# Two unread matmuls between two score units of the attention slots, and five in place of three ahead of them

### Which function is being tuned?

```python
# first sublayer: causal attention, 16 heads of size 8
k = _layernorm(jnp.einsum('bte,fe->btf', x, Wk).reshape(B, T, 16, 8), kln_g, kln_b) * E ** (-0.25)
q = _layernorm(jnp.einsum('bte,fe->btf', x, Wq).reshape(B, T, 16, 8), qln_g, qln_b) * E ** (-0.25)
v = jnp.einsum('bte,fe->btf', x, Wv).reshape(B, T, 16, 8)
dot = jnp.where(causal, -jnp.inf, jnp.einsum('bihd,bjhd->bhij', q, k))
out = jnp.einsum('bhij,bjhd->bihd', jax.nn.softmax(dot, axis=-1), v).reshape(B, T, E)
out = jnp.einsum('bte,fe->btf', out, Wo) + bo
# second sublayer: a soft mixture of 8 experts with 64 slots each
logits = jnp.einsum('bsd,etd->bset', rms_norm(x, gamma_x), rms_norm(slot_embeds, gamma_slot))
# third: a delta-rule recurrence and a gated MLP; fourth: a ternary MLP
```

### Which lines change?

The three unread matmuls ahead of the score units at (1, 1) become five, and two more are put between the two units (k is then PU + 3, with PU = 8 units in a group). All go to the bank that the transpose of the maxima writes next. It happens once in each of the 8 attention slots: 32 more unread matmuls in all.

```diff
@@ def scores(b, gg, jt, turn)
                 for k in range(gg * PU + 2 * jt, gg * PU + 2 * jt + 2):
+                    if k == PU + 3:
+                        idle_matmuls(2, ring.bank("nm1"))
                     _, _, pr = p_units[k]
                     pairs.wait_free(pe, f"s{k}", *turn)
@@ def slot(b, moe, front, tail, before, last=False)
                             if (gg, jt) == (1, 1):
-                                idle_matmuls(3, ring.bank("nm1"))
+                                idle_matmuls(5, ring.bank("nm1"))
                             scores(b, gg, jt, turn)
```

### What did one profiled run look like?

One profiled execution on the slowest core, in us unless ns is written; L12 is line 12 of the kernel. 1 busy time (PEld: TensorE's weight loads), 2 busy tenths in 40 slices (PEclk: granted clock), 3 DMA queues, 4 the chain that ended last, 5 costly groups with the idle time before them and its releaser, 6 DMA issues.

```text
span 1260.6 us, 19062 instructions
## 1 busy us (share of the span) xinstructions
PE 1123.2 (89%) x6017; PEld 593.1 (47%) x6017; DVE 938.1 (74%) x2152; ACT 624.2 (50%) x1233; POOL 443.2 (35%) x576
## 2 busy tenths in 40 slices
PE   5989999999999999999999920588999999999997
PEld 2434455554554445635546510343545545555453
DVE  5647637666687887878987999998889898897131
ACT  1160744736637456375384512334665575565542
POOL 3040321302345154262530002443745637546310
PEclk8989999999999998999999965699999999999999
DMA  4221020221322313313212654302022021110000
GB/s 119 77 85 43 28 91 10 87 69 34 118 63 90 104 35 117 79 61 118 62 38 64 169 143 128 80 10 53 18 53 61 18 61 48 22 33 9 17 9 9
DMA packets 85107, 79.83 MB, mean 63 GB/s; under 512 B 42128, under 2 KB 62736, under 8 KB 83024
## 3 DMA queue, kind: packets, MB, share of 16 engines
q1 hardware_dynamic: 84768, 78.88, 22.5%
q10 hardware_dynamic: 272, 0.13, 0.0%
HBM read 43.17 MB, written 35.00 MB: 62 GB/s over the span
## 4 chain that ended last, share of the span: by engine, by line
PE 68%; DVE 18%; ACT 7%; issue 5%; POOL 1%; DMA 1%; SPq 1%; ACTq 0%; DVEq 0%; POOLq 0%
PE ps L1582 15%; PE ps L1563 8%; PE ps L1059 6%; PE ps L1133 5%; PE ps L1094 5%; PE ps L1104 4%; PE ps L1097 3%; PE ps L1120 3%; PE ps L1573 3%; ACT arena L1719 2%; DVE arena L2190 2%; PE ps L1210 2%; PE ps L1200 2%; ACT arena L1692 2%; PE ps L1162 2%
## 5 line engine op out<-in xcount | busy, mean ns | idle before, releaser
L2190 DVE TENSOR_REDUCE arena<-ps 128x4 f32<-128x512 f32 (+2 forms) x192 | 198.0, 1042 | 49.0 <-PE ps L1097 47.5
L1582 PE MATMUL ps<-arena,late 128*128 128x512 f32 x512 | 226.8, 595 | 0.3 <-ACT arena L1913 0.3
L1692 ACT ACTIVATE arena<-ps 128x512 f32<-128x512 f32 (+2 forms) x196 | 106.8, 568 | 225.1 <-PE ps L1059 113.2
L1719 ACT ACTIVATE arena<-ps 128x1024 f32<-128x1024 f32 (+3 forms) x256 | 169.0, 711 | 33.9 <-PE ps L1120 32.7
L869 POOL TENSOR_SCALAR_AFFINE_SELECT arena<-arena 128x512 f32<-128x512 f32 x128 | 89.5, 702 | 234.8 <-ACT arena L1719 234.8
L1582 PEld LDWEIGHTS ps<-arena,late 128*128 128x128 f32 x512 | 96.2, 191 | 114.3 <-issue 111.9
L975 POOL TENSOR_TENSOR arena<-arena 128x256 f32<-128x256 f32 x128 | 93.4, 730 | 131.5 <-issue 88.7
L1913 ACT ACTIVATE arena<-ps,f_s 128x512 f32<-128x512 f32 x128 | 83.2, 688 | 108.7 <-PE ps L1582 98.6
L1563 PE MATMUL ps<-arena,late 128*128 128x512 f32 x256 | 114.9, 601 | 2.1 <-ACT arena L1913 2.1
L1104 PE MATMUL ps<-mask_qk,ident_b 128*128 128x512 bf16 x349 | 94.6, 397 | 14.4 <-DVE arena L2632 14.4
L1059 PE MATMUL ps<-ident,arena 128*128 128x128 f32 (+1 forms) x576 | 92.5, 295 | 11.5 <-ACT arena L1692 7.0
(11 more groups left out here) (235 smaller groups left out, 1871.8 us busy)
## 6 DMA issues: line engine op xcount, KB each, us to landing
qr<-q_rep SPq DMA_DIRECT2D x16, 512.0 KB, 4.0
kr<-k_rep SPq DMA_DIRECT2D x16, 512.0 KB, 4.8
scan_d<-late SPq DMA_DIRECT2D x6, 1104.0 KB
arena<-scan_d SPq DMA_DIRECT2D x12, 552.0 KB, 6.7
q_rep<-hilo SPq DMA_DIRECT2D x24, 256.0 KB, 3.0
k_rep<-hilo SPq DMA_DIRECT2D x24, 256.0 KB, 3.2
proj_d<-arena SPq DMA_DIRECT2D x8, 768.0 KB, 5.1
late<-proj_d SPq DMA_DIRECT2D x6, 768.0 KB, 4.4
```

The lines of the kernel that those rows point to most:

```text
L1582: last = pe.matmul(ps[:, ring2.bank(f"{n}{c}"), :], w[:, k, c * P:(c + 1) * P], src[:, k, :], start=(k == 0), stop=(k == HC - 1))
L1692: return act.activation(dst, src(ps[:, bank, :]), func, **kw)
L1719: act.activation(prob[:, gg % 2, 2 * pr:2 * pr + 2, p_off[jt]:p_off[jt] + w], ps[:, bank:bank + 2, 0:w], ACT.Exp).then_inc(p_taken, 1)
L2190: v.tensor_reduce(heads[:, 2 * pr:2 * pr + 2, gs[0]:gs[-1] + 1], ps[:, at:at + 2, 0:len(gs) * w].rearrange("p q (n w) -> p q n w", w=w), X ...
```

### How fast was the old version?

| what | value |
|---|---|
| device time, median of 3 runs | 1262.46 us (1262.18 to 1263.49) |
| the profiled execution, its own time / its span | 1262.32 us / 1260.6 us |
| busy: PE, DVE (VectorE), ACT, POOL | 1123.2, 938.1, 624.2, 443.2 us |
| share of PE in the chain that ended last | 68% |
| mean granted clock of TensorE | 0.949 |
| PE idle before score units (L1120) until ACT L1719 was done, 60 to 700 us | 10.0 us, 29 times |
| start of the second score unit at (1, 1) in successive slots | 146.99, 226.16, 308.50, 391.98, 472.73, 556.12, 637.00 us |
| granted clock, 228 to 232, 312 to 316, 476 to 480 us | 0.58, 0.50, 0.50 |
| granted clock in the same part of the other three slots from 144 to 560 us | 1.00 |

### What was predicted before the run?

TensorE was taken to lead the kernel, with 68% of the chain that ended last. Falls worth 6.8 us, minus 0.9 us for the added matmuls, gave 5.9 us less: 1256.6 us, range 1253.3 to 1262.5 us.

### What happened to the run time?

Run time stayed within half a per cent, down by 0.3%.

The changed kernel took 1259.4 us in the median of 8 runs (1257.82 to 1260.57), beside 1264.21 us (1261.57 to 1265.95) for the kernel before in as many runs on the same chips. The ratio is 0.997, with a 95% interval of 0.996 to 0.9979: faster by 0.3%, or 3.8 us (0.003 x 1262.46), with 2.7 to 5.0 us inside the interval; the two medians themselves lie 4.8 us apart. The profiled execution took 1259.79 us with a span of 1258.0 us, 2.6 us shorter than the span before. The mean granted clock rose from 0.949 to 0.957.

What follows compares the result with a forecast made beforehand.

Steps and rivals of the forecast that it cites:

- this spot: Before the two score units: PE idles 0.49 and 0.47 us on ScalarE; two unread matmuls, 0.44 us, fit each wait.
- the three falls: Half-clock stretches in three of the slots from 144 to 560 us, worth 6.8 us together, all expected to go.
- Like stretches: Second score unit to next group's products: 10.09 us in a slot with a fall, 7.43 without, so 2.66 us.
- the step that failed: First and last slot, where the waits are missing or shorter: the added matmuls cost 0.9 us in all.
- no fall would come in their place: With the idle stretch ahead of the fall filled, none was expected to replace the three; 5.9 us less.

### Why the prediction missed its size

A slot is one pass of the attention code, one for each of eight sequences and counted from 0; a score unit is two matmuls whose result ScalarE takes; a fall is a stretch in which TensorE's granted clock is at half; and the added matmuls are the four more in each slot whose result nothing reads, two ahead of a pair of score units and two between them.

The main cause of the measured gain: the added matmuls keep TensorE's clock at full speed in slots 1 to 6. Those slots took 409.13 us before, with three falls to half clock, and 402.41 to 402.43 us in all five profiles in which two matmuls stood between the score units of these slots, without a fall: 6.7 us less. The two variants with none between there kept 6.84 and 10.28 us at half clock and took 405.03 and 406.53 us. With the added matmuls in the first slot alone, which delays the other slots alike, falls remained and the kernel took 1.0006 of the time before. With them everywhere but in the first slot, which delays nothing, the falls went and the kernel took 0.9956. So filling waits did it, and not a shift in time. It isn't one lucky profile: the mean granted clock of single executions was 0.955 to 0.957 in the 8 of the changed kernel and 0.955 to 0.959 in 10 more, and 0.952 or less in all 39 of the kernel before on the chips of the experiments. The Trainium skill says in TensorE: Matmul & The Clock Gate, Part 1, that "the default state is throttled, and activity releases the throttle"; the traces agree, as unread matmuls in waits of 0.5 us brought these stretches from 0.50 to 0.58 up to 1.00.

Point by point:

- That TensorE (PE) leads but waits on ScalarE at this spot, 0.49 and 0.47 us, and that two unread matmuls fit in each wait: right. Five took 1.25 us in place of 0.82 for three, two took 0.61 us, and the second score unit came 0.92 us behind the first, as before (0.91).
- That the three falls cost 2.66 + 2.66 + 1.5 = 6.8 us and would all go: right, 6.7 us. With one fall of 6.84 us left, slots 1 to 6 were 2.6 us longer than with none. The Trainium skill, in TensorE: Matmul & The Clock Gate, Terms, puts the penalty at about the throttled time times (1 - K/N), with K/N the share of clock pulses let through; for the 6.84 us fall that would be 3.4 us, an estimate. Like stretches gave 2.66 us, so the measurement decides. Of the difference 0.29 us is a wait on ScalarE ahead of the last products, which the slot without a fall has and the slot with one doesn't; the rest was not taken apart.
- That the added matmuls cost 0.9 us in the first and the last slot together: this is the step that failed, mis-sized. The first slot alone lost 2.07 us, and 1.7 to 2.1 us in all four profiles with both pairs there; without them it lost nothing. TensorE enters these score units at half clock in that slot and has no wait at them, so the 0.85 us of the first pair and about 0.5 us of the second came in full. In the two profiles in which the fall behind them, near 88 us, was 6.8 us long and not 3.4, 1.1 us more was lost there; in the two in which it stayed at 3.4 us, only 0.3 us. In the last slot the added matmuls cost another 0.5 us at the point followed, which ScalarE's pace took up by the next group of heads. So first and last slot lost 2.2 to 2.6 us, and not 0.9.
- That no fall would come in their place: right for slots 1 to 6, not always behind them. The last slot had a fall of its own before the change, 6.84 us long. In the first profile of the changed kernel it was 13.64 us and the slot took 3.86 us more than before; in a second profile of the same kernel it was 6.80 us and the slot took 0.53 us more, which is the added matmuls' own price there.
- The sum: forecast 6.8 - 0.9 = 5.9 us less. In the first profile the gain was 6.70 - 2.07 - 3.86 = 0.77 us up to the last slot, and another 1.80 us came behind it. In the second it was 6.72 - 1.90 - 0.53 = 4.29 us, and 0.36 us behind. The ratio of 0.997 is 3.8 us less (2.7 to 5.0), about two thirds of the forecast; with the added matmuls at 2.2 to 2.6 us in place of 0.9 the sum would have been 4.1 to 4.5 us.

What stays open: why the last slot's fall is long in one execution and short in the next, why before the change three slots with like waits (0.41 or 0.49 us, and 0.47 us) kept the clock, and why two matmuls between the units were enough where two ahead weren't, in one profile each. The stretch behind the last slot has the same code in every kernel here and took 608.7 to 612.9 us from one profile to the next, by and large with 68 to 85 us at half clock in it, so differences of 2 us in the whole are below what one profile can explain.

### What carries over to other kernels?

Where a stretch is repeated and the clock falls in some repeats, the cost can be read by laying a repeat with a fall over one without; that term came out within 0.1 us here. The repeats that differ need more care, above all the first one, which had neither the waits nor, at its start, the full clock, and lost about 2 us to its added matmuls and what they set off. With none added in that slot nothing was lost there, and the gain in the other slots stayed. And what a fall costs hangs on who sets the pace behind it: in the last slot a fall cut from 6.8 to 3.4 us moved the slot by 0.23 us.

### What did the runs show of the hardware?

The clock fell behind stretches in which no single idle gap was above 0.5 us: 0.49, 0.47 and 0.32 us within 4 us. The same three gaps left it at 1.00 in two other slots of the same execution. The last of the three, in the kernel before:

```profile
310.57 0.58 PE L1120 MATMUL ps<-qr,kr 32*128 32x256 f32 x2 [0.32 <-ACT arena L1719]
```

These matmuls took 0.58 us, where the same two took 0.38 us at full clock. Filling one of the three, that of 0.47 us, was enough to keep it up in the profile with the two matmuls between alone. And one kernel on unchanged inputs showed falls of different length in two executions, 13.64 and 6.80 us in the last slot, with that slot 3.3 us apart (84.74 and 81.41 us), so that a single profile of such a kernel is uncertain by some 3 us there.
